# Masked products transposed by block transposes and DMAs, with a reordered beginning, deeper w3 loads and gathered bias rows

**Trace summary.** How to read it: one execution, slowest core, us unless ns; L and a number is a source line. 1 busy time by engine, 2 the same in 40 slices (tenths; PEclk the granted TensorE clock), 3 DMA queues, 4 the chain that set the end, 5 groups by cost and what they waited for, 6 DMA issues and landing times.

```text
span 300.9 us, 4311 instructions
## 1 busy us (share of the span) xinstructions
PE 290.7 (97%) x1545; PEld 245.7 (82%) x1545; DVE 203.5 (68%) x445; ACT 139.6 (46%) x226; POOL 67.7 (22%) x72
## 2 busy tenths in 40 slices
PE   4899999999999999999999999899999999999995
PEld 4798888888788888888889888788788888888885
DVE  4974188899989998977776997733657523541532
ACT  1557464498496210676677455556813220211200
POOL 5509200077700202000020333200054122102000
PEclk9999999999999999999999999999999999999999
DMA  6929980000460114321012989932256424232101
GB/s 236 363 82 314 390 332 0 0 1 3 121 257 0 26 51 164 119 85 54 0 36 71 386 281 307 330 117 78 106 175 176 143 70 139 75 109 97 70 37 36
DMA packets 19851, 40.90 MB, mean 136 GB/s; under 512 B 2513, under 2 KB 4353, under 8 KB 19826
## 3 DMA queue, kind: packets, MB, share of 16 engines
q1 hardware_dynamic: 16690, 32.15, 30.6%
q0 software_dynamic: 3136, 8.43, 9.3%
HBM read 27.97 MB, written 12.61 MB: 135 GB/s over the span
## 4 chain that ended last, share of the span: by engine, by line
PE 76%; DVE 11%; ACT 9%; DMA 1%; issue 1%; DVEq 0%; SPq 0%; ACTq 0%
PE bank L1164 19%; PE bank L1166 19%; PE bank L1165 19%; PE bank L1276 8%; ACT act_junk L547 7%; PE bank L1285 5%; PE bank L1324 3%; PE bank L1248 2%; DVE s L990 2%; DMA s<-x 1%; DVE mag_rows L760 1%; DVE stats L743 1%; DVE xnT_low L734 1%; PE bank L1336 1%; ACT w_high L539 1%
## 5 line engine op out<-in xcount | busy, mean ns | idle before, releaser
L1164 PE MATMUL bank<-w_high,xnT_high 128*128 128x512 f32 (+2 forms) x192 | 71.8, 374 | 0.7 <-DVE xnT_low L734 0.7
L1166 PE MATMUL bank<-w_high,xnT_low 128*128 128x512 f32 (+2 forms) x192 | 71.5, 373 | 0.0
L1165 PE MATMUL bank<-w_low,xnT_high 128*128 128x512 f32 (+2 forms) x192 | 71.5, 372 | 0.0
L547 ACT ACTIVATE act_junk<-mag_rows,cur 128x1376 bf16<-128x1376 f32 x25 | 36.1, 1443 | 13.8 <-DVE cur L919 7.7
L1164 PEld LDWEIGHTS bank<-w_high,xnT_high 128*128 128x128 f32 x192 | 36.1, 188 | 6.7 <-DVE xnT_low L734 1.1
L1165 PEld LDWEIGHTS bank<-w_low,xnT_high 128*128 128x128 f32 x192 | 36.1, 188 | 5.6
L1166 PEld LDWEIGHTS bank<-w_high,xnT_low 128*128 128x128 f32 x192 | 36.1, 188 | 5.4
L1164 PE MATMUL bank<-w_high,sdT_high 128*128 128x512 f32 (+3 forms) x99 | 36.9, 373 | 0.0
L1166 PE MATMUL bank<-w_high,sdT_low 128*128 128x512 f32 (+3 forms) x99 | 36.7, 370 | 0.0
L1165 PE MATMUL bank<-w_low,sdT_high 128*128 128x512 f32 (+3 forms) x99 | 36.5, 369 | 0.0
L1126 DVE TENSOR_TENSOR y_sb<-mix_g,bank 128x512 f32<-128x512 f32 x7 | 4.8, 688 | 34.6 <-PE bank L1166 33.9
(11 more groups left out here) (210 smaller groups left out, 516.9 us busy)
## 6 DMA issues: line engine op xcount, KB each, us to landing
slot_y<-y_sb SPq DMA_DIRECT2D x1, 4096.0 KB, 17.5
slot_y<-y_sb SPq DMA_DIRECT2D x16, 256.0 KB, 3.8
s<-w_gate_t SPq DMA_DIRECT2D x2, 1024.0 KB, 12.4
xn_rows<-mag_rows SPq DMA_DIRECT2D x1, 2048.0 KB, 9.0
w_raw<-w_up_t SPq DMA_DIRECT2D x2, 1024.0 KB, 6.7
w<-expert_w SPq DMA_DIRECT2D x4, 512.0 KB, 4.0
w_more<-expert_w SPq DMA_DIRECT2D x4, 512.0 KB, 5.2
w_raw<-w_down_t SPq DMA_DIRECT2D x2, 1024.0 KB, 7.1
```

Source lines behind the costliest of these rows:

```text
L547: nc.scalar.activation(act_junk[:], mag[:, i, :], ACT.Sign, bias=cur[h][:, 0, i:i + 1], scale=-1.0, accum_out=signs[h][:, i:i + 1]).then_i ...
L1164: TE.matmul(dst, stat_high, mov_high, start=first, stop=False)
L1165: TE.matmul(dst, stat_high, mov_low, start=False, stop=False)
L1166: return TE.matmul(dst, stat_low, mov_high, start=False, stop=last)
```

**Starting point.**

- time, median of 3 runs: 301.63 us (301.45 to 301.85)
- profiled execution, its own time: 302.72 us
- its span: 300.9 us
- PE busy: 290.7 us (97%)
- DVE busy: 203.5 us (68%)
- ACT busy: 139.6 us (46%)
- POOL busy: 67.7 us (22%)
- DMA: 19,851 packets, 40.90 MB, mean 136 GB/s
- chain that ended last: PE 76%, DVE 11%, ACT 9%, DMA 1%, issue 1%
- granted TensorE clock: full in all 40 slices

**Task.**

```python
xn = layernorm(x)
# part 1: sparsified gated product
s = silu(xn @ w_gate.T)                       # [1024, 1376]
s = where(|s| among the 688 smallest of its row, 0, s)
s = s * (xn @ w_up.T)
a = s @ w_down.T                              # contracts over 1376: s must be transposed
# part 2: mixture of experts
scores = softmax(xn @ router_w + router_b) + router_bias
gate   = the top 2 experts of the best 2 groups, weight = score
y  = sum_e gate_e * ((silu(xn @ w1_e + b1_e) * (xn @ w2_e + b2_e)) @ w3_e + b3_e)
z  = (silu(xn @ sw1 + sb1) * (xn @ sw2 + sb2)) @ sw3 + sb3
out = x + a * silu(y + z)
```

**Change tried.**

1. The masked products are no longer transposed by TensorE. VectorE transposes each tile of `s` in place in blocks of 32x32; four DMAs store it to DRAM (`turned`) so that each run of 32 values (128 bytes) lands in its place, and two DMAs load it back as rows of 128 values, into the place of tiles of `s` that are free. Three tiles are stored during the expert tiles, the rest during the down projection.
2. The gates are no longer transposed, and the bias matmul of each tile is gone; GpSimd gathers the two rows of b3 for each token and VectorE multiplies and adds them.
3. At the beginning the low parts of the last weight piece go from GpSimd to VectorE, and the normalisation of the later tiles is interleaved with the splits.
4. w3 has four buffers in place of two.

```diff
+        turned = nc.dram_tensor("turned", [NT * I, P], F32).ap()
-        w3 = sb("w3", [P, 2, H])
+        w3 = sb("w3", [P, 4, H])
+        turned_back = lambda t: s[:].rearrange("p t n -> p (t n)")[:, t % 2 * IC * P:(t % 2 + 1) * IC * P]
+        bk = [w12[:, :, k * H:(k + 1) * H] for k in range(TOP_K)]
 # SyncE
+            def store_turned(t):
+                sp.wait_ge(S["s_turned"], t + 1)
+                rows = turned[t * I:(t + 1) * I, :]
+                for q in range(0, P, BLOCK):
+                    sp.dma_start(rows[:, q:q + BLOCK].rearrange("(c a) b -> a c b", a=BLOCK),
+                                 s[q:q + BLOCK, t, :].rearrange("p (c b) -> p c b", b=BLOCK)
+                                 ).then_inc(turned_stored[t % 4], 16)
+            def load_turned(t):
+                for done in ((t, t + 1) if t < 2 else (t,)):
+                    sp.wait_ge(turned_stored[done % 4], 64 * (done // 4 + 1))
+                if t >= 2:
+                    sp.wait_ge(S["sdT_split"], 3 * (t - 1))
+                whole = (IC - 1) * P
+                sp.dma_start(turned_back(t)[:, 0:whole].rearrange("p (k m) -> p k m", m=P),
+                             turned[t * I:t * I + whole, :].rearrange("(k p) m -> p k m", p=P)
+                             ).then_inc(turned_loaded[t % 2], 16)
+                sp.dma_start(turned_back(t)[0:I_LAST, whole:], turned[t * I + whole:(t + 1) * I, :]
+                             ).then_inc(turned_loaded[t % 2], 16)
             for j in range(FULL):
                 if j >= 2:
                     sp.wait_ge(S["y_psum"], j - 1)
-                    next_w3(experts[j], j % 2, experts[j - 2])
+                    if j + 2 < FULL:
+                        next_w3(experts[j + 2], (j + 2) % 4, experts[j - 2])
...
+                if 11 <= j < 14:
+                    store_turned(j - 11)
+                elif j >= 14:
+                    load_turned(j - 14)
...
+            for t in range(3, 6):
+                store_turned(t)
+            load_turned(2)
             for t in range(NT):
...
                 sp.wait_ge(S["o_ready"], t + 1)
                 sp.dma_start(out[t * P:(t + 1) * P, :], o_sb[:, t % 2, :]).then_inc(out_stored[t % 2], 16)
+                if t < 2:
+                    store_turned(t + 6)
+                if t + 3 < NT:
+                    load_turned(t + 3)
 # GpSimd
+            def gather_bias(t):
+                for k in range(TOP_K):
+                    pool.indirect_dma_start(
+                        out=bk[k][:, t % 2, :], out_offset=None, in_=expert_b3,
+                        in_offset=bass.IndirectOffsetOnAxis(ap=expert_k[k][:, t:t + 1], axis=0)
+                    ).then_inc(bk_loaded[t % 2], 16)
 # ScalarE
             def product_high(t):
+                act.wait_ge(turned_loaded[t % 2], 32 * (t // 2 + 1))
...
-                    nc.scalar.activation(sdT_high[:, t % 2, 4 * q * P:(4 * q + n) * P],
-                                         bank[q][:, 0:n * P], ACT.Copy).then_inc(S["sdT_high_ready"], 1)
+                    nc.scalar.activation(sdT_high[:, t % 2, cols], turned_back(t)[:, cols], ACT.Copy
+                                         ).then_inc(S["sdT_high_ready"], 1)
 # VectorE
+            for t in range(HALF):
+                row_stats(t)
+            row_scales(0)
             normalise(0)
+            last_low(0)
+            normalise(1)
+            last_low(1)
+            last_low(2)
+            transposed_low(0)
...
+            def turn_blocks(t):
+                dve.wait_ge(S["s_masked"], t + 1)
+                dve.wait_ge(S["su_ready"], (t + 1) * NP_)
+                V.transpose(s[:, t, :], s[:, t, :]).then_inc(S["s_turned"], 1)
             for j in range(5 + HALF, FULL):
                 mul_h(j, j % 2)
                 for k in LOW_AFTER[j]:
                     low_down(k)
+                if j < 15:
+                    turn_blocks(j - 9)
...
-                step(V.scalar_tensor_tensor(mix, yk[0][:, b, :], val[0][:, t:t + 1], bank[Z_BANKS[b]][:], ALU.mult, ALU.add))
-                V.scalar_tensor_tensor(mix, yk[1][:, b, :], val[1][:, t:t + 1], mix, ALU.mult,
-                                       ALU.add).then_inc(S["mix_ready"], 1)
+                step(V.scalar_tensor_tensor(mix, bk[0][:, b, :], val[0][:, t:t + 1], sb3_all[:], ALU.mult, ALU.add))
+                step(V.scalar_tensor_tensor(mix, bk[1][:, b, :], val[1][:, t:t + 1], mix, ALU.mult, ALU.add))
+                dve.wait_ge(yk_loaded[b], 16 * TOP_K * (t // 2 + 1))
+                step(V.scalar_tensor_tensor(mix, yk[0][:, b, :], val[0][:, t:t + 1], mix, ALU.mult, ALU.add))
+                step(V.scalar_tensor_tensor(mix, yk[1][:, b, :], val[1][:, t:t + 1], mix, ALU.mult, ALU.add))
+                dve.wait_ge(S["z_psum"], t + 1)
+                V.tensor_tensor(mix, mix, bank[Z_BANKS[b]][:], ALU.add).then_inc(S["mix_ready"], 1)
 # TensorE
-                    for q in range(NT):
-                        ins = TE.transpose(bank[6 + q // 4][0:E + 1, (q % 4) * P:(q % 4 + 1) * P], gates[:, q, :], ident[:])
...
-            def transpose_products(t):
-                pe.wait_ge(S["s_masked"], t + 1)
-                for q in range(3):
...
-                        ins = TE.transpose(bank[q][0:b - a, (k % 4) * P:(k % 4 + 1) * P], s[:, t, a:b], ident[:])
...
-                TE.matmul(dst[:], gateT[:, rows], b3_stack[:], start=True, stop=False)
```

More of the change, by code:

```diff
@@ L56, in gated_block_kernel @@
     HALF = NT // 2
-    GATE_SPLITS = HC + NP_ - 1
+    GATE_HIGHS, GATE_SPLITS = HC + NP_ - 1, NP_ - 1
     BITS = 31
     ROUNDS = 5
-    STACKED = [slice(32 * n, 32 * n + E + 1) for n in range(3)]
-    STACK = 64 + E + 1
     X_PARTS = ((0, 2), (2, HALF), (HALF, NT))
@@ L66, in gated_block_kernel @@
     WARM = 14
+    BLOCK = 32
     WINDOW = 7
@@ L108, in gated_block_kernel @@
         sb12 = sb("sb12", [P, 2 * SC])
-        b3_stack = sb("b3_stack", [STACK, H], F32R)
+        sb3_all = sb("sb3_all", [P, H])
         rb_all = sb("rb_all", [P, 2, E])
@@ L168, in gated_block_kernel @@
         val = [sb(f"val{k}", [P, NT]) for k in range(TOP_K)]
-        gates = sb("gates", [P, NT, E + 1])
+        expert_k = [sb(f"expert_k{k}", [P, NT], I32) for k in range(TOP_K)]
         rank_e = sb("rank_e", [P, E])
@@ L242, in gated_block_kernel @@
             shared_psum ssil_ready shT_ready
-            w12_loaded0 w12_loaded1 w12_loaded2 w12_loaded3 w3_loaded0 w3_loaded1 xg_loaded0 xg_loaded1 xg_loaded2 xg_loaded3 xgT_psum xgT_ready
-            h_psum sil_ready hT_ready y_psum y_ready y_stored0 y_stored1 all_y_stored y_zero y_zeroed
-            up_psum su_ready sdT_psum sdT_high_ready sdT_split down_psum z_psum yk_loaded0 yk_loaded1
+            w12_loaded0 w12_loaded1 w12_loaded2 w12_loaded3 w3_loaded0 w3_loaded1 w3_loaded2 w3_loaded3 xg_loaded0 xg_loaded1 xg_loaded2 xg_loaded3 xgT_psum xgT_ready
+            h_psum sil_ready hT_ready y_psum y_ready y_stored0 y_stored1 all_y_stored y_zero y_zeroed w12_free
+            up_psum su_ready s_turned turned_stored0 turned_stored1 turned_stored2 turned_stored3
+            turned_loaded0 turned_loaded1 sdT_high_ready sdT_split down_psum z_psum yk_loaded0 yk_loaded1 bk_loaded0 bk_loaded1
             x_again0 x_again1 mix_ready g_ready o_ready out_stored0 out_stored1 dve_step""".split()
@@ L249, in gated_block_kernel @@
         x_loaded = [S[f"x_loaded{n}"] for n in range(len(X_PARTS))]
-        out_stored, yk_loaded = pair_of("out_stored"), pair_of("yk_loaded")
-        w12_loaded, w3_loaded = [S[f"w12_loaded{n}"] for n in range(4)], pair_of("w3_loaded")
+        out_stored, yk_loaded, bk_loaded = (pair_of(n) for n in ("out_stored", "yk_loaded", "bk_loaded"))
+        w12_loaded, w3_loaded = ([S[f"{w}_loaded{n}"] for n in range(4)] for w in ("w12", "w3"))
         xg_loaded = [S[f"xg_loaded{n}"] for n in range(4)]
         y_stored, x_again = pair_of("y_stored"), pair_of("x_again")
+        turned_stored, turned_loaded = [S[f"turned_stored{n}"] for n in range(4)], pair_of("turned_loaded")
         thr_ready, act_counted = pair_of("thr_ready"), pair_of("act_counted")
@@ L318, in load_w12, with load_w3 @@
                 sp.dma_start(w12_slots[slot], expert_w12[bass.ds(e * P, P), :]).then_inc(w12_loaded[slot], 16)
-            def load_w3(e, b):
-                sp.dma_start(w3[:, b, :], expert_w3[bass.ds(e * P, P), :]).then_inc(w3_loaded[b], 16)
+            def load_w3(e, slot):
+                sp.dma_start(w3[:, slot, :], expert_w3[bass.ds(e * P, P), :]).then_inc(w3_loaded[slot], 16)
             def next_w12(e, slot, there):
@@ L327, in next_w12, with next_w3 @@
                     load_w12(e, slot)
-            def next_w3(e, b, there):
+            def next_w3(e, slot, there):
                 with sp.If(e == there):
-                    sp.sem_inc(w3_loaded[b], 16)
+                    sp.sem_inc(w3_loaded[slot], 16)
                 with sp.If(e != there):
-                    load_w3(e, b)
+                    load_w3(e, slot)
```

(142 more changed lines are left out.)

22 lines of the change are left out of this document (3 added, 19 removed).

**Predicted.** The prediction took TensorE to bound the kernel wherever the change acts. 301.6 less 12.4 of removed work, less 1 for the beginning, plus 4 of stall gave 292 us, 286 to 308 in 8 cases of 10.

**After the run.** The kernel now needs 8.3% more time.

The changed kernel takes 326.66 us (326.31 to 327.75, three runs) against 301.63 us: ratio 1.083, 95% interval 1.079 to 1.087. It is 25.0 us slower. The profiled execution spans 324.3 us against 300.9.

A forecast was written before the change was run, and what follows sets the result against it.

The forecast's parts named there:

- What TensorE is rid of: On TensorE's chain: 9.6 us of tile transposes, 1.9 of bias matmuls and 0.9 of gate transposes go, 12.4 us together.
- the reordered beginning: In the two early windows: 1 us won of the 1.4 us in which TensorE has no work.
- Store, load and bias gathers just fit: Down projection: a tile is needed every 9.2 us, DMA engines are 0.58 busy, and the added DMA work still fits.
- its slower case: Down projection: 128-byte runs cost some 26 ns, a store 9 us; DMA engines set the pace, about 315 us; slower 0.34.
- 4 us of stall: First tile's load waits for two stores and queues behind a third, while TensorE wants it near 212: about 4 us.
- The prediction's bounds for a store: Store of one 704 KB tile: 1.8 us by bytes alone, 30 us by packets at 88 ns; estimated 3 to 5 us.
- The block transposes of VectorE: VectorE has room for them, being 1.94 us busy of 6.
- a w3 further ahead brings nothing: Loading w3 ahead gains nothing, because TensorE doesn't wait for it.

**Why the prediction was wrong.**

The changed kernel was forecast at 292 us, in a range of 286 to 308, as faster; it took 326.7 us in place of 301.6.

**The main cause.** Sending the masked products through DRAM fills the 16 DMA engines in the down projection, and TensorE waits 29.7 us for tiles to come back. With this part alone undone the kernel took 298.4 us, so the part costs 28.2 us net. 19.7 us of it belong to the short scattered runs of the stores: with whole rows of 5,504 bytes in their place, same bytes and same waits, it took 307.0 us. The rest stays with any trip of this volume in this order, 8.5 us above the 298.4, besides the 9.6 us of transposes that were to be won; its share of volume and of order was not separated.

**What TensorE is rid of: right.** The prediction took 12.4 us for the transposes of products and gates and the bias matmuls, and 1 us for the reordered beginning. With the transposes of products left on TensorE, the other parts together gave 3.5 us (301.9 to 298.4), against 0.9 + 1.9 + 1 = 3.8 foreseen. The beginning by itself was not run; at the first expert tile the changed kernel was 2.0 us ahead (`hT` written at 164.9 in place of 167.0), 0.9 of it for the gates, which leaves about the 1 us foreseen.

**"Store, load and bias gathers just fit": the step that failed.** The prediction held that the DMA engines could do this work for a tile within the 9.2 us that TensorE takes for one. The terms were never added: with its own 3 to 5 us for a store, 3 for a load and a share of 0.58 already taken (5.3 us) they make 11 to 13 us before any gather. The first queue's packet time is 47.0% of 324.3 us in the changed kernel (152.4 us of each engine) and 31.7% of 296.5 us (94.0) without the round trip: 58.4 us, 7.3 per tile for a store and a load. The prediction had 3 to 5 for the store, and 3 for the load in its slower case, so the size was right. But the engines were already busy for 0.36 of the time on average (window 232 to 268 of the kernel before, where a tile with its transposes took 10.6 us: 3.8 us a tile); the bias gathers raise the second queue from 9.3% of 300.9 us to 15.1% of 296.5 us, 2.1 us per tile. 3.8 + 7.3 + 2.1 = 13.2 us of DMA work for every 9.2 us, an estimate, since three of the eight tiles are stored before the down projection. The share measured from 232 to 268 is 0.98, at 216 GB/s. Where the engines are full, time follows their work: 128-byte runs have 18.6 us more packet time than whole rows (152.4 against 44.0% of 304.2, 133.8) and cost 19.7 us. Leaving out the bias gathers, which no wait of TensorE ends on, gave 8.8 us. One thing was not tried: all stores and loads go out from SyncE, and sharing them between two issuing engines would show how much of the loss is the engines' work and how much is SyncE held in its issues.

**4 us of stall: mis-sized, and the others missed.** The only wait foreseen was 4 us for the load of the first tile. There it was 7.65 us, after 4.64 us just before, when SyncE was held by the stores and the expert outputs were stored late. Then 13.2 us ahead of tile 2, behind twelve store DMAs that took 19.5 us to issue, and 4.3 us ahead of tile 4. The order of issue decides where TensorE waits, and little of how much: with the load of tile 2 put ahead of those stores the wait went to tile 3 (16.0 us) and the kernel took 320.2 us, 6.4 less.

**The clock: not thought of.** After each hole the granted clock was 0.50 of full speed, and 31 product intervals took 0.43 us in place of 0.23: 6.3 us. The Trainium skill's page "TensorE: Matmul & The Clock Gate", section "Part 1: The HAM clock gate", says that an idle TensorE drops to 1.2 GHz; this trace agrees, with 0.50 in the window from 250 to 256 us.

**The price of a short run.** The prediction's bounds for a store, by bytes (1.8 us) and by packets (30 us), were far apart, and its way to be slower (315 us, with the engines as the pace of the down projection) named the mechanism that won; slower had a chance of 0.34. Its sizes were not right either: 12 us a tile for store and load against 7.3 measured, and 315 us against 326.7, with the waits where they fell and the clock left out. The runs say: 128 bytes 326.7 us, 344 bytes 323.0 (the better of two, the other 328.0), 512 bytes 311.1, whole rows 307.0; the first queue's packet time per engine goes the same way, 152.4, 150.6, 137.2 and 133.8 us. The Trainium skill's page "DMA: Bandwidth & Descriptors", section "Specifications", says that transfers under 512 B are below line rate and are done as read-modify-write. The step between 344 and 512 bytes agrees with it; what the engine does inside is shown by no run here. 344 bytes is also no multiple of 32, and 256 bytes, or 344 aligned, weren't tried, so alignment isn't ruled out; nor is where the runs land in DRAM, which changed along with their length.

**The block transposes of VectorE: right for the six between the expert tiles.** 1.60 us for a tile of 128x1376, and no wait of TensorE ends on them. The last two stand in the down projection, and the chain into the wait ahead of tile 4 runs through the one of tile 7 and through the longer mixing of experts and biases, so VectorE was not quite off the path there. That a w3 further ahead brings nothing was not tried alone.

**What to carry to other kernels.**

Before work is taken from a full engine and given to DMA, add up the DMA engines' time per step of the loop (what they do now, plus store, load and every gather that the change brings) and hold it against the length of the step; a mean share for the whole kernel says nothing. Price a strided store by the length of its contiguous runs, not by its bytes alone: with runs of 128 and 344 bytes it was here far dearer than with 512 bytes and whole rows. When the sum is over the step, another order of issue mostly moves the wait (6.4 us of 25 came back here), and each hole costs some clock of TensorE besides.

**What the runs showed of the hardware.**

- Issuing a DMA takes long while the DMA engines are full: a store of 172 KB took SyncE 0.30 us at best and 1.3 us in the median in 128-byte runs (3.6 us at most), 0.53 us in the median with whole rows. Everything behind it on SyncE was late, such as the store that frees a buffer. From the changed kernel's rows on the line of the stores:

```profile
L382 SPq DMA_DIRECT2D turned<-s x32: 303/1317/3581, 197.6 to 271.8; - x32
```

- With the engines' share at 0.94 to 1.11, they moved 201 to 208 GB/s with 128-byte stores in the mix (326 in one window at 1.12), and 359 GB/s at 1.00 with whole rows. The share alone does not say how much is moved.
- The 43,008 more packets of the 128-byte stores (73,184 against 30,176) raised the packet time by 18.6 us on each of 16 engines, which is 6.9 ns of one engine for each packet. The 15,360 more of the 344-byte stores (45,536 against 30,176) raised it by 16.7 us, 17.4 ns each: the price was not one per packet.
